# One residual buffer, loaded in two halves, in the projection stage of a transformer layer

**Trace summary.** One profiled execution on the slowest core, in us unless ns is written; L12 is line 12 of the kernel. 1 busy time (PEld: TensorE's weight loads), 2 busy tenths in 40 slices (PEclk: granted clock), 3 DMA queues, 4 the chain that ended last, 5 costly groups with the idle time before them and its releaser, 6 DMA issues.

```text
span 3367.8 us, 41951 instructions; the slowest of 8 cores (3349.6 to 3367.8 us)
## 1 busy us (share of the span) xinstructions
PE 2727.1 (81%) x14421; PEld 1217.4 (36%) x14609; DVE 764.0 (23%) x2136; ACT 1650.2 (49%) x1969; POOL 305.6 (9%) x383
## 2 busy tenths in 40 slices
PE   4688789887789887889787475785799999999997
PEld 2332123322124221233221111332466566666664
DVE  2343143242243341332321111332000000000000
ACT  0045845757656648557557474453233433433333
POOL 1000010011110101100100111112100000000000
PEclk8898989999999999999989798887999999999999
DMA  5300010010100100100000801565611111111110
GB/s 83 51 14 7 7 32 10 7 38 7 32 7 8 39 7 11 32 7 7 26 7 10 140 18 61 199 232 185 91 56 38 57 32 38 57 32 38 57 32 26
DMA packets 88204, 155.16 MB, mean 46 GB/s; under 512 B 26208, under 2 KB 50944, under 8 KB 85952
## 3 DMA queue, kind: packets, MB, share of 16 engines
q0 software_dynamic: 32736, 100.69, 11.9%
q1 hardware_dynamic: 55264, 51.78, 5.6%
HBM read 135.14 MB, written 50.86 MB: 55 GB/s over the span
## 4 chain that ended last, share of the span: by engine, by line
PE 63%; DMA 9%; issue 9%; ACT 9%; DVE 8%; POOL 1%; DVEq 0%; SPq 0%; ACTq 0%; POOLq 0%
PE ps L1412 12%; PE ps L1361 12%; PE ps L920 12%; PE ps L845 7%; ACT arena L875 7%; DMA arena<-w 4%; PE ps L406 4%; PE ps L396 3%; PE ps L1076 3%; DMA arena<-x 3%; PE ps L610 2%; PE ps L600 2%; DVE arena L444 2%; PE ps L453 2%; DVE arena L901 1%
## 5 line engine op out<-in xcount | busy, mean ns | idle before, releaser
L875 ACT ACTIVATE arena<-ps,cbt 128x1024 bf16<-128x1024 f32 x896 | 976.8, 1112 | 490.3 <-PE ps L845 488.8
L920 PE MATMUL ps<-arena 128*65 128x512 bf16 x2304 | 735.3, 402 | 262.4 <-DVE arena L901 92.8
L1361 PE MATMUL ps<-arena 128*128 128x256 bf16 x4096 | 539.7, 276 | 41.0 <-ACT arena L1382 22.7
L1412 PE MATMUL ps<-arena 128*128 128x512 bf16 x1932 | 516.0, 383 | 55.5 <-DVE stats L1474 22.5
L1382 ACT ACTIVATE arena<-ps,b1f 128x256 bf16<-128x256 f32 x512 | 237.3, 473 | 608.3 <-PE ps L1412 573.2
L1361 PEld LDWEIGHTS ps<-arena 128*128 128x128 bf16 x4096 | 402.8, 99 | 208.5 <-issue 59.5
L845 PE MATMUL ps<-arena 64*128 64x512 bf16 x2304 | 466.3, 403 | 0.0
L920 PEld LDWEIGHTS ps<-arena 128*65 128x65 bf16 x2304 | 181.3, 112 | 543.1 <-issue 514.0
L891 ACT ACTIVATE arena<-ps,cbt 128x1024 bf16<-128x1024 f32 (+3 forms) x256 | 199.8, 793 | 207.2 <-PE ps L845 207.0
L845 PEld LDWEIGHTS ps<-arena 64*128 64x128 bf16 x2304 | 110.5, 93 | 505.9 <-issue 505.8
L1412 PEld LDWEIGHTS ps<-arena 128*128 128x128 bf16 x2048 | 199.5, 99 | 194.0 <-issue 62.8
(11 more groups left out here) (96 smaller groups left out, 1574.9 us busy)
## 6 DMA issues: line engine op xcount, KB each, us to landing
rb<-r_s POOLq DMA_DIRECT2D x64, 256.0 KB, 3.4
arena<-x SPq DMA_DIRECT2D x8, 2048.0 KB, 9.7
x_s<-arena POOLq DMA_DIRECT2D x8, 2048.0 KB, 8.1
arena<-x_s SPq DMA_DIRECT2D x16, 1024.0 KB, 6.3
out<-arena POOLq DMA_DIRECT2D x16, 1024.0 KB, 8.2
arena<-x POOLq DMA_DIRECT2D x16, 512.0 KB, 6.9
attn_s<-arena POOLq DMA_DIRECT2D x8, 1024.0 KB, 5.0
arena<-w POOLq DMA_DIRECT2D x8, 1024.0 KB, 11.9
```

Source lines behind the costliest of these rows:

```text
L875: return sc.activation(Pb, quad, AF.Exp, bias=cbcol, scale=0.125)
L920: r = t.matmul(PS[0:65, 3072 + 512 * hh : 3584 + 512 * hh], va[:, 65 * (NKT * hh + j) : 65 * (NKT * hh + j) + 65], Pb[:, 512 * hh : 512 * ...
L1361: r = t.matmul(bank(bki)[:, 0:TGC], w1sb[:, FF * fc + 128 * hc : FF * fc + 128 * hc + 128], x2Tt[:, TGC * fc : TGC * fc + TGC], start=(fc ...
L1412: r = t.matmul(bank(2 + 2 * tc + oh), htile[:, 128 * tc : 128 * tc + 128], w2sb[:, 1024 * hc + 512 * oh : 1024 * hc + 512 * oh + 512], sta ...
```

**Timings so far.**

| what | value |
|---|---|
| measured times | 3375.03 and 3591.15 us (median 3483.09) |
| profiled execution, its own time | 3369.3 us |
| its span, slowest core | 3367.8 us |
| spans of the cores | 3349.6 to 3367.8 us |
| PE busy | 2727.1 us (81% of the span) |
| ACT busy | 1650.2 us (49%) |
| DVE busy | 764.0 us (23%) |
| DMA, mean over the span | 46 GB/s, 155.16 MB |

**Reference program.**

```
def _layernorm(x, axis=-1, eps=1e-5): ...
x = x0                                   # (8, 4096, 1024)
q, k, v = split(x @ c_attn_kernel.T + c_attn_bias)      # 16 heads of 64
a = softmax(q * scale @ k.T + causal bias) @ v
x = _layernorm(x + a @ c_proj_kernel.T + c_proj_bias)
h = gelu(x @ w1 + b1)                    # 4096 wide
x = _layernorm(x + h @ w2 + b2)
```

**Change tried.** The buffer of x is loaded by two transfers of two tiles each, on two semaphores. The first half's load waits for the fourth y2 of the group before, the second half's for the last. The first four y2 of a group wait for the first load, the other four for the second. The buffer has its size and place as before.

```diff
-    xld_user = [None]
+    xld_user = [None, None]
...
-        x_ld = sp_dma(
+        x_ld_a = sp_dma(
             "sx0",
             [(
-                xtg.rearrange("p (c f) -> p c f", c=4, f=1024),
-                x_d[TGA * g : TGA * g + TGA, :].rearrange("(c p) f -> p c f", p=128),
+                xtg[:, 0:2048].rearrange("p (c f) -> p c f", c=2, f=1024),
+                x_d[TGA * g : TGA * g + 256, :].rearrange("(c p) f -> p c f", p=128),
             )],
             (xld_user[0],) + joinAB,
-            f"xldB{g}",
+            f"xldBa{g}",
+        )
+        x_ld_b = sp_dma(
+            "sx1",
+            [(
+                xtg[:, 2048:4096].rearrange("p (c f) -> p c f", c=2, f=1024),
+                x_d[TGA * g + 256 : TGA * g + TGA, :].rearrange("(c p) f -> p c f", p=128),
+            )],
+            (xld_user[1],) + joinAB,
+            f"xldBb{g}",
         )
...
-                    (mm, x_ld) + y2_readers_par[g % 2]
+                    (mm, x_ld_a if tc < 2 else x_ld_b) + y2_readers_par[g % 2]
...
-        xld_user[0] = y2_evs[-1]
+        xld_user[0] = y2_evs[3]
+        xld_user[1] = y2_evs[-1]
```

**Effect.** The edit saved 0.72% of the run time.

The kernel became a little faster: 3348.33 us median against 3375.58 us, a ratio of 0.9928 with a 95% interval of 0.9917 to 0.9939, which is 21 to 28 us. The profiled execution took 3348.57 us (before 3369.3), and its slowest core spanned 3346.9 us (before 3367.8).

A forecast was written before the change was run, and what follows sets the result against it. The single-buffered load of x held the projection stage at 26.6 us a group against TensorE's 20.1; at an estimated 21.3, 7 x 5.3 = 37 us plus 1 us come off 3369.3, giving 3332 us, range 3312 to 3366.

The forecast's parts named there:

- 37 us forecast: Projection stage: gain of 7 x 5.3 = 37 us, besides 1 us in the first group.
- the wait on x would mostly go: Start of each projection group: first half's load should land as the group begins, second is first needed over 8 us later.
- TensorE needs about 20.1 us a group: Projection stage: eight projections at full clock take 17.2 us, the transposes between groups 2.9 us, together 20.1 us.
- the clock follows the idle time: Projections after the wait run slowly, eight matmuls 3.57 us against 1.83 later; less wait gives the clock less reason to drop.
- the 5.3 us a group: Projection stage: step of a group falls from 26.6 us to an estimated 21.3 us, in seven groups.
- the earlier start: Load of x in halves: the first half's load starts four projections (8.6 us) earlier.
- Traffic: Projection stage: 19 us of DMA work a group; a 20.1 us step would nearly fill the engines and stretch loads.
- The slower way: Halves and stores hold each other up, a further half load (5.3 us) in each of eight groups: 42 us, 3412 us.

**Why the prediction was right, and what it mis-sized.**

**The main cause.** Before, two gates (things that must be done first) stood in front of the first residual addition of each group: the 2 MB load of x, and VectorE's own queue, in which that addition stands behind all statistics of the group before. The load was the later by little. The change took it away, and the queue became the limit. The waits of the kernel before show the size: VectorE waited 42.1 us for x in eight waits, 25.8 of it in the first group, so 16.3 us, or 2.3 us a group, in the seven others. Over the eight cores this wait and the length of the stage rise together, from 11.8 us and 197.7 us to 23.7 us and 207.4 us. The stage became 19 us shorter (200.6 to 181.65 us from the first addition to the last, median of the cores). TensorE's own waits for this addition fell from 35.6 to 18.9 us on the slowest cores, by 16.7 us; the rest was not separated, and some of it is time at the slow clock behind those waits. When the first two additions were also put ahead of the last statistics in VectorE's order, the stage fell to 159.0 us and the kernel to 3329.65 us; the same order with x still in one load made the stage 212.7 us long, no gain.

**Right.** The time fell, to 3348.33 us, inside the range of 3312 to 3366 us, though by about half of the 37 us forecast (3369.3 to 3348.57 us in the profiled executions). That the wait on x would mostly go held: it is gone from VectorE's waits on the slowest core. That TensorE needs about 20.1 us a group held: with both gates gone it stepped by 19.9 us (2138.18 to 2158.04). That the clock follows the idle time held as well: after the change, in the group around 2200 us, the eight matmuls behind the remaining 2.76 us of idle time took 3.57 us at a granted clock of 0.50; with no idle time ahead of them, at a granted clock of 1.00, eight take 1.83 us. The ratio of 1.95 is close to that of the clock's two levels, 1.2 and 2.4 GHz.

**Mis-sized: the 5.3 us a group.** The forecast took the whole difference between the step of 26.6 us and TensorE's 20.1 us, 6.5 us, as wait on x and its after-effect, and kept 1.2 us back for traffic. The step fell to 24.5 us, by 2.1 us and not 5.3, and the stage by 19 us instead of the 38 forecast. The error was to take the load, which ended last, for the only thing that ended late. In the timeline of the kernel before, the last statistic started at 2207.85 us and the first addition at 2209.07 us, 1.2 us later: with x in place at once, the addition could still not have started before about 2208. The statistics were as late before as after: the last one starts 8.77 us behind the first of the transposes in both timelines (2199.08 to 2207.85 and 2189.23 to 2198.00). After the change the addition starts at 2198.18 us, as the statistic that started at 2198.00 makes way, though its projection had been done for some 4 us and its half of x was in. The Trainium skill, in "TensorE: Matmul & The Clock Gate", section "Architectural detail: the array is 16× 32×32, not 1× 128×128", says that VectorE's queue is a strict FIFO. The trace agrees.

**Right outcome, wrong reason: the earlier start.** The forecast let the first half start 8.6 us earlier and drew the gain from that. With both halves issued at the old place the stage took 182.65 us, against 181.65 us with the early start. So the forecast came out in its range in part by luck: it named the wrong source of the gain. What counts is that the first 1 MB lands within the 8 us that VectorE's queue takes anyway; the whole 2 MB took 9.7 us in the median.

**Traffic.** The forecast kept 1.2 us a group for DMA engines that would be nearly full. After the change they were not (share 0.76, 250 GB/s, from 2200 to 2250 us), so that was not what held the gain. It was a limit in waiting: with the additions moved ahead in VectorE's order too the share was 0.95 at 302 GB/s, and ScalarE then waited in five groups, up to 6.8 us, for the store of the normalised rows, whose buffer exists once.

**The slower way.** The forecast's way to a slower time was a further half load a group (5.3 us); nothing of it showed. After the change VectorE waited for a half of x once on one of the eight cores, in its first group, and on the seven others never.

**What to carry to other kernels.**

Before pricing the removal of a wait, look at what the waiting instruction would do next without it: on an engine that works in program order, find the instruction ahead of it and see when that one ended. The total of the wait in the list of waits (here 16.3 us outside the first group), with the slow clock behind it, is nearer to the gain than the difference between a stage's step and its busiest engine's work. And when a buffer cannot be doubled, two half loads into it can be enough, even if both are issued at the old place, as long as the first half lands before the next gate opens.

**What the runs showed that was not expected.**

- A wait moved forward in an in-order queue can cost: with x in one load, the addition placed ahead of ready statistics made the stage 12 us longer, and on the slowest core the median load of 2 MB took 12.9 us to land instead of 9.7. The store of the normalised rows then went out closer ahead of the load; whether that slowed it was not separated.
- With the additions moved ahead as well, the stage ran for several groups at the pace of TensorE at full clock while the DMA engines were 0.95 busy; 2 MB stores then took up to 15.5 us to land. The Trainium skill, in "DMA: Bandwidth & Descriptors", section "Issuing engines are not separate DMA queues", says that transfers issued by different engines interleave on the same 16 DMA engines. No run here shows it: with the moved additions GpSimd's stores took 11.8 us to land in the median (7.8 before the change) and SyncE's loads of the attention output 10.6 us (10.1), but with the halves alone the stores took 13.1 us and those loads 7.2.
- With the scratch output of ScalarE's squares moved to other memory, so that they need not wait for the transposes, the stage took 174.5 us, about 1 us a group less, where 0.4 was expected. TensorE's waits for the additions fell by 0.6 us a group (18.9 to 14.6 us in seven); where the rest comes from was not separated.
